# Scoring two tiles before weighing the preceding two in a masked graph attention kernel

### What is the reference?

```python
Wh, We = x @ W, entity_embs @ W                    # [8192, 64] each
scores = (Wh @ a1)[:, None] + (We @ a2)[None, :]   # s_row + t_column, 8192 x 8192
e = where(scores > 0, scores, 0.2 * scores)
e = where(adj > 0, e, -9e15)
attention = softmax(e, axis=1)
h = elu(attention @ entity_embs + x)
return layernorm(x + h)
```

### What was edited?

TensorE's loop scores two tiles together where the next use is a tile as well and it is in the same pair or isn't by ScalarE, and then weighs all tiles up to the one before those two, and adds up the pairs that end there. Besides, the segments' lengths, the share of tiles by ScalarE, two leads, the number of tiles whose guard comes by a row matmul, the cut of the entities' load (25 and 40 tiles in place of 24 and 41), the tile at which VectorE begins with their second part, and one step at which partial sums are joined are set anew.

```diff
-SEGMENTS = [2, 10, 12, 17, 24]
-ON_ACT = [0.34, 1, 0.67, 0.75, 0.6]
-LEADS = [1, 3, 6, 5]
-ROW_TILES = [2, 3, 4, 3, 6]
-T_TILES = [0, 24]
-T_AT = [0, 20]
+SEGMENTS = [2, 11, 12, 16, 24]
+ON_ACT = [0.36, 0.97, 0.7, 0.75, 0.52]
+LEADS = [1, 4, 6, 5]
+ROW_TILES = [2, 5, 4, 3, 6]
+T_TILES = [0, 25]
+T_AT = [0, 17]
 T_BLOCK = 16
-CUTS = [18, 23]
+CUTS = [18, 25]
...
-JOIN_AT = 10
+JOIN_AT = 11
...
-            scored = []
+            scored, weighed_tiles = 0, 0
+
+            def weigh_until(end):
+                nonlocal weighed_tiles
+                for k in range(weighed_tiles, end):
+                    weigh(k)
+                for k in range(weighed_tiles, end):
+                    if ENDS_PAIR[k] and k not in ADDED:
+                        add_up(k)
+                weighed_tiles = max(weighed_tiles, end)
+
             for u, (kind, q) in enumerate(USES):
                 slot = u % Z_SLOTS
                 if kind == TILE:
-                    if q not in scored:
-                        score(q, u)
-
-                    if q + 1 < KT and not BY_ACT[q + 1] and USES[u + 1][0] == TILE and q not in scored:
-                        score(q + 1, u + 1)
-                        scored.append(q + 1)
-                    if q >= LAG:
-                        weigh(q - LAG)
-                        if ENDS_PAIR[q - LAG] and q - LAG not in ADDED:
-                            add_up(q - LAG)
+                    if q == scored:
+                        together = 1
+                        if q + 1 < KT and USES[u + 1][0] == TILE and (PAIR[q + 1] == PAIR[q] or not BY_ACT[q + 1]):
+                            together = 2
+                        for i in range(together):
+                            score(q + i, u + i)
+                        scored += together
+                        weigh_until(scored - LAG)
```

### What does the profiler show before the change?

The page is one execution under the profiler, slowest core; times in us unless marked ns, Lnnn a source line. Parts: engine busy times, 40 slices in busy tenths (PEclk is TensorE's granted clock), DMA queues, the critical chain, the costliest instruction groups (busy, mean ns, idle before and its releaser), DMA issues.

```text
span 199.1 us, 2870 instructions; the slowest of 8 cores (196.7 to 199.1 us)
## 1 busy us (share of the span) xinstructions
PE 151.5 (76%) x785; PEld 39.2 (20%) x785; DVE 129.9 (65%) x255; ACT 136.0 (68%) x144; POOL 32.8 (16%) x51
## 2 busy tenths in 40 slices
PE   1405340289997699969999999899999989999700
PEld 0104100211312122312213212221133212222200
DVE  3296679648997897978948695731224494760494
ACT  2003124278897988767999998779899999994210
POOL 7940000000000000000000000000587733600000
PEclk9999999999999999999999999999999999999975
DMA  4999999999999999999999500000579994990001
GB/s 61 200 168 174 163 173 229 222 175 174 184 165 180 173 164 179 178 177 166 186 169 175 106 0 0 0 2 11 211 194 188 195 199 87 193 208 5 3 0 54
DMA packets 5738, 27.34 MB, mean 137 GB/s; under 512 B 892, under 2 KB 986, under 8 KB 4442
## 3 DMA queue, kind: packets, MB, share of 16 engines
q0 software_dynamic: 4752, 24.38, 68.2%
q1 hardware_dynamic: 826, 2.77, 5.6%
q10 hardware_dynamic: 144, 0.00, 0.0%
HBM read 36.49 MB, written 0.26 MB: 185 GB/s over the span
## 4 chain that ended last, share of the span: by engine, by line
PE 45%; DMA 21%; DVE 18%; issue 10%; ACT 2%; POOL 2%; DVEq 1%; another core or an unknown queue 0%; ACTq 0%; POOLq 0%
DMA mask<-adj 21%; PE acc L597 20%; PE z L577 11%; PE acc_den L613 8%; DVE largest L784 4%; DVE mask L768 3%; POOL mask L383 2%; DVE t_raw L716 2%; DVE largest L712 2%; PE z L583 1%; ACT probs L419 1%; DVE largest L792 1%; PE z L549 1%; PE z L630 1%; PE acc_den L623 1%
## 5 line engine op out<-in xcount | busy, mean ns | idle before, releaser
L412 ACT ACTIVATE z<-s_row,t 128x1024 f32<-128x1024 f32 x48 | 53.5, 1114 | 9.1 <-DVE t_max L804 6.0
L597 PE MATMUL acc<-probs,ent_sb 128*64 128x512 f32 x204 | 54.7, 624 | 0.2 <-ACT probs L422 0.2
L419 ACT ACTIVATE probs<-z,t 128x1024 f32<-128x1024 f32 x39 | 42.9, 1108 | 10.0 <-PE z L577 5.8
L577 PE MATMUL z<-mask,score_weights 128*128 128x512 bf16 x130 | 39.4, 396 | 4.4 <-ACT beta_row L435 3.8
L768 DVE TENSOR_SCALAR mask<-mask,w_col 128x1024 bf16<-128x1024 bf16 x65 | 28.9, 481 | 10.1 <-DMA mask<-adj 9.6
L784 DVE TENSOR_TENSOR largest<-largest,mask 128x2048 bf16<-128x2048 bf16 (+1 forms) x24 | 28.7, 1197 | 0.7 <-DVE mask L768 0.5
L613 PE MATMUL acc_den<-probs,ones 128*1 128x512 f32 x188 | 25.8, 591 | 0.0
L826 DVE SCALAR_TENSOR_TENSOR probs<-s_row,t_neg,z 128x1024 f32<-128x1024 f32 x12 | 15.3, 1278 | 15.0 <-PE z L577 15.0
L390 POOL DMA_DIRECT2D mask<-mask x3 | 1.7, 556 | 129.2 <-ACT mask L419 127.8
L422 ACT ACTIVATE probs<-probs,t_col 128x1024 f32<-128x1024 f32 x12 | 13.7, 1145 | 6.5 <-DVE probs L826 6.5
L577 PEld LDWEIGHTS z<-mask,score_weights 128*128 128x128 bf16 x130 | 8.7, 98 | 42.2 <-issue 40.0
(11 more groups left out here) (116 smaller groups left out, 118.1 us busy)
## 6 DMA issues: line engine op xcount, KB each, us to landing
mask<-adj POOLq DMA_DIRECT2D x8, 1280.0 KB, 76.2
mask<-mask POOLq DMA_DIRECT2D x10, 512.0 KB, 4.9
mask<-adj POOLq DMA_DIRECT2D x4, 768.0 KB, 35.7
mask<-probs POOLq DMA_DIRECT2D x4, 512.0 KB, 7.4
mask<-adj POOLq DMA_DIRECT2D x3, 512.0 KB, 25.5
ent_sb<-ent SPq DMA_DIRECT2D x1, 1312.0 KB, 15.3
mask<-adj POOLq DMA_DIRECT2D x1, 1024.0 KB, 76.4
ent_sb<-ent SPq DMA_DIRECT2D x1, 768.0 KB, 7.6
```

Source lines behind the costliest of these rows:

```text
L412: nc.scalar.activation(scores(u % Z_SLOTS), s8_row[:], ACT.Relu, bias=t_8[:, k:k + 1]).then_inc(relu_made, 1)
L419: ins = nc.scalar.activation(probs_of(k), scores(slot), ACT.Exp, bias=t_2[:, k:k + 1])
L577: mm = pe.matmul(z[:, slot, half], score_weights[:], mask[:, k, half_cols(half)], start=not BY_ACT[k], stop=True, skip_group_check=True)
L597: mm = pe.matmul(acc[half * F:(half + 1) * F, :], ent_sb[:, k, :], probs_of(k)[:, half_cols(half)], start=(k == FIRST[s]), stop=(k == FIRS ...
```

### What were the times without the change?

| | before |
|---|---|
| time, median of 3 runs | 201.76 us (201.74 to 201.88) |
| profiled execution, its time | 200.64 us |
| its span, slowest core | 199.1 us (cores 196.7 to 199.1) |
| PE busy | 151.5 us, 76% |
| DVE busy | 129.9 us, 65% |
| ACT busy | 136.0 us, 68% |
| POOL busy | 32.8 us, 16% |

### What was predicted before the run?

The prediction took TensorE's chain to bound the kernel from about 86 to 186 us, with ScalarE close behind. Its terms, -2.1 - 1.0 - 0.5 + 0.9 = -2.7 us, gave 199.1 us, between 197.0 and 201.6.

### Faster or slower?

New time over old: 0.9839, so faster.

The kernel after takes 198.56 us (median of 4 runs, 198.21 to 198.92), the one before 201.81 us (4 runs): a ratio of 0.9839, 95% interval 0.9815 to 0.9863, so 3.2 us faster. The profiled executions differ by less, 198.25 us against 200.64 us, because the profiled one of before was shorter than every other execution of that kernel on record (200.93 us and more).

A forecast was written before the change was run, and what follows sets the result against it.

The forecast's parts named there:

- TensorE's chain sets the end from about 86 us on, and merging couples saves 0.26 us each: From about 86 to 186 us the waits are almost only TensorE's; each newly paired couple of tiles saves 0.26 us.
- The new loop pairs about 8 more couples behind the last guard, -2.1 us, and some 4 ahead of it, -1.0 us: About 8 more couples paired after the last guard (126.46 us), -2.1 us, and some 4 before it, -1.0 us.
- 17 couples in the old kernel: In the whole old loop, pairing was said to happen only ahead of a VectorE tile, 17 times in all.
- 0.9 us of the gain is lost to waits for the second tile's exponential: On newly paired tiles, some gain was expected lost to waits for the second tile's exponential: +0.9 us.
- the lower share is what lets TensorE keep its gain: In the last segment, two fewer tiles take ScalarE's first activation, 2.2 us less there, letting TensorE keep its gain.
- The rival of the prediction: TensorE and ScalarE alternate, some 0.3 us lost at each of about 14 couples, segment 2's guard later: 203.5 us; slower, chance 0.15.
- The last guard comes earlier, -0.5 us: At segment 4's guard, needing the same data, VectorE's preceding waits for scores (4.8 us in 100 to 127 us) shrink: -0.5 us.
- segment 2's guard waits for one tile more: Segment 2 ends a tile later, so its guard waits for one more tile of adj, about 1.6 us.
- TensorE's idle time absorbs this: At segment 3's guard, TensorE's idle time, part of 14.3 us ahead of the guard's transposes, should absorb most of that delay.

### Why the time was right, and its steps only in part

The prediction said 199.1 us, by way of 2.7 us less; measured were 198.56 us and 3.2 us less. The direction, the size and the limit were right: TensorE sets the end. The reasons were right only in part. The gain, 1.6%, is clear of the noise.

**The main cause of the outcome** is the new numbers, not the new order of scoring. With all new numbers and the old loop the kernel took 198.40 us (ratio to before 0.9838, 0.9814 to 0.9862), with both 198.56 us (0.9839), and with the new loop alone 202.73 us, slower than before by 0.5% (0.2 to 0.8%). Called the last stretch here is the time from the last guard's turn on TensorE to the turn of the last denominators: 59.2 us before, 56.8 us after. The gain has three parts:

- *ScalarE's share of the last segment, 0.6 to 0.52.* Behind the last guard it is worth 0.8 us with the old loop and old lengths (59.2 to 58.4 us), and 1.3 us in the kernel after (58.1 with the old share, 56.8 us without). It makes each second tile VectorE's, so that TensorE scores more tiles in couples, and takes waits for relus and exponentials away (2.0 to 0.9 us in the kernel after).
- *Segment 3 with 16 tiles in place of 17.* The lone last tile's adding up, 0.97 us, leaves the last stretch, where TensorE is busy 58.4 of 59.3 us, and two groups go with it: 59.2 to 57.9 us behind the last guard with the lengths alone. The lone tile is now in segment 1, which has 11 tiles.
- *Leads, row tiles and the other numbers.* The lengths by themselves made the kernel slower (202.54 us, ratio 1.0034, 1.0010 to 1.0058), for the last guard came late. The other numbers brought it from 201.55 us (lengths and share) to 198.40 us with the part behind the last guard unchanged (56.7 and 56.6 us): the wait for the guard's row fell from 2.0 to 0.3 us, and the clock no longer dropped to 0.83 between 70 and 80 us on half of the cores. Both count (on the cores that kept their clock the last guard still came up to 2 us later than with all new numbers), and how exactly they split the 3.2 us isn't settled. This is also what the kernel after gains on the kernel before ahead of the last guard: 40 of 41 executions of before have a core with a mean granted clock of 0.976 or less, none of the 4 of after.

The prediction's steps:

**TensorE's chain sets the end from about 86 us on, and merging couples saves 0.26 us each: right as a price for most tiles.** A group of scores takes 0.54 us for one tile and 0.97 us for two, so 0.11 us comes once for each group; a group of weighings takes 1.01 and 1.87 us, so 0.15 us comes once for each, whether scores or an adding up follow. But the first tiles of a segment (6 in the last one), whose guard is added by a matmul of its own (line 583), save nothing on scores when paired: one takes 0.86 us, two 1.72 us. One such tile scored alone (new numbers, old loop), then two together (the kernel after), each up to the start of the weighing:

```profile
135.42 0.60 PE L577 MATMUL z<-mask,score_weights 128*128 128x512 bf16 x2
135.96 0.39 PE L583 MATMUL z<-beta_row,ones_bf 1*128 1x512 bf16 x2
136.28 1.08 PE L597 MATMUL acc<-probs,ent_sb 128*64 128x512 f32 x4
```

```profile
134.68 0.61 PE L577 MATMUL z<-mask,score_weights 128*128 128x512 bf16 x2
135.22 0.39 PE L583 MATMUL z<-beta_row,ones_bf 1*128 1x512 bf16 x2
135.54 0.60 PE L577 MATMUL z<-mask,score_weights 128*128 128x512 bf16 x2
136.08 0.39 PE L583 MATMUL z<-beta_row,ones_bf 1*128 1x512 bf16 x2
136.40 1.94 PE L597 MATMUL acc<-probs,ent_sb 128*64 128x512 f32 x8
```

With the pairing taken out of the kernel after, its time rose to 206.06 us, by 7.5 us, of which 2.4 us behind the last guard for 13 groups of each kind; 13 x 0.26 = 3.4 us had been expected. Three of the 13 couples hold such first tiles (0.3 us), and idle time fell by 0.2 us; the other 0.5 us of the difference stay open. The Trainium skill, on the page "TensorEngine Tiling (Array Packing)", section "Key Properties", says that changing the tiling mode drains TensorE. The trace agrees as far as it goes: scores are 128 columns wide, weighings 64, and the 0.11 and 0.15 us come once for each group and not for each matmul; the drain itself isn't seen in it.

**The new loop pairs about 8 more couples behind the last guard, -2.1 us, and some 4 ahead of it, -1.0 us: failed as a cause.** In the last stretch 13 couples are scored together in place of 8, and 12 of them come with the old loop as soon as VectorE's tiles alternate; couples weighed together are 13 in place of 5, and 8 of them come with the old loop. With the new numbers the loop saves 0.5 us of TensorE's busy time there (56.3 to 55.9 us) and adds 0.7 us of idle time, so the stretch is 56.6 us without it and 56.8 us with it. With the old numbers it pairs two tiles by ScalarE, and that makes TensorE wait for relus: 2.1 us in three waits, the stretch 59.2 to 60.0 us. Ahead of the last guard the order has 14 couples of scores in place of 6, more than the 4 additional ones of the prediction, and they bring 0.2 us and not 1.0 us: with the new numbers it is 61.7 us from segment 2's guard to the last with the old loop (on seven of eight cores) and 61.5 us with the new one. The prediction took a change in the source to be a change in the order; it should have written down which couples the old loop already makes with the new shares. It had also counted 17 couples in the old kernel, which is the number of tiles by VectorE; the old loop scores 14 couples.

**0.9 us of the gain is lost to waits for the second tile's exponential: right in kind and nearly in size, but hidden in the whole.** TensorE's idle time in the last stretch is 0.9 us before and 1.0 us after. With the new numbers and the old loop it is 0.3 us: the loop adds 0.7 us, all but a little of it in one wait for an exponential, and the numbers had taken 0.6 us away. With the new loop alone the idle time is 2.3 us. The prediction's premise that the lower share is what lets TensorE keep its gain held: with the old share put back in the kernel after, TensorE waits 2.0 us for ScalarE in place of 0.9 us. The rival of the prediction, a slower 203.5 us by turns of TensorE and ScalarE, is in part what the new loop does with the old numbers: 202.73 us. (Its price isn't the sum that it names: 14 losses of 0.3 us beyond the gain, 4.2 us, would give 206 us on top of before; only on top of the forecast do they come near 203.5 us.)

**The last guard comes earlier, -0.5 us: about right in size, by another way.** The profiled executions don't show it: the last guard's median start over the cores was 124.7 us before and 125.2 us after. But the one of before was 1.1 us shorter than the median of its runs. By the spans of all executions (less the last stretch and the tail of 13.3 to 13.5 us; worked out, not traced) the last guard on the slowest core came 0.7 us earlier, 127.6 to 126.9 us, and with 0.1 us in the tail this makes the rest of the measured gain, 3.2 - 2.4 = 0.8 us. The prediction gave VectorE's waits for scores as the reason; what the runs show is a shorter wait of TensorE for the guard's row (1.8 to 0.5 us) and a clock that no longer falls behind it. That segment 2's guard waits for one tile more, and that TensorE's idle time absorbs this, are both so: this guard came at 64 us in place of 62 us, and from it to segment 3's guard TensorE did ten tiles in place of nine and idled 1.4 us in place of 2.9 to 3.7 us.

**What was missed altogether** is the adding up of the lone tile, 0.97 us, readable ahead of the run: a group of acc_den with 4 records that takes as long as those with 8, in the part behind the last guard. That the new numbers shorten TensorE's wait for the guard's row, and that the clock then keeps its level, was missed too. Two errors thus offset each other: 1.5 us were expected ahead of the last guard (1.0 + 0.5) where about 0.7 us came, and 1.2 us behind it (2.1 - 0.9) where 2.4 us came. That the sum came out near the measured time is in this part luck.

### What carries over to other kernels?

When a change alters both the order of the work and the numbers of a schedule, list what order each of them gives by itself before putting a price on it: a pairing rule is worth little where the numbers already make most of the pairs, and it costs where it asks for two inputs at once from an engine that is nearly full. Take the price of a pair for each kind of tile: here the first tiles of a segment save less than the others. Work that comes in units (a pair, a packed group of matmuls) costs a whole unit for its remainder, so put the odd tile where the limiting engine waits anyhow. A gain behind a synchronisation point can be undone by that point's coming later: after a change, measure both the place of the last one and the length behind it, and take the place over all cores and executions, since one profiled execution can be an unusual one (here the last guard of before stood at 124.7 us in it, 1.4 us ahead of the median core of all executions).

### What did the runs show of the hardware?

- The sum of a column over the partitions costs TensorE the same 0.97 us for two tiles (four matmuls on four column groups of the array) as for one (two on two): packing saved nothing for the lone tile. The Trainium skill, on the same page and in the same section, says that tiles of the array can work in parallel; the two groups of 4 and 8 records at 0.97 us agree.
- A wait of TensorE for a guard's row has a second price. In the kernel with the new lengths and share but the old lead it waits 2.0 us, and on four of eight cores the granted clock then averaged 0.83 from 70 to 80 us (part of it at 1.2 GHz in place of 2.4 GHz). On one of them the three groups behind the wait took 4.1 us in place of 2.5 us. TensorE was busy 8.0 to 8.9 us of these 10 us on the four cores, and 8.0 to 8.8 us on the four whose clock stayed at 1.00, so its busy time in this window doesn't tell them apart. A core or an execution differs in this with the same program.
- The last stretch is the same within 0.1 us on all eight cores of the profiled execution in seven of the ten kernels (within 0.2 us in two more, and in the one with the share alone one core is 0.5 us shorter), while its beginning moves by 1.5 to 4.4 us between cores. So a difference of about 0.2 us can be read in it, and in the whole time only one of about 0.5 us.
